# Self attention of a decoder layer: the causal mask moved from TensorE into VectorE's maximum, and three steps reordered

### What is the reference?

```python
# x: (16, 256, 512), ctx: (16, 256, 512), float32
def attn(x):                       # 16 heads of 32
    xn = layernorm(x) * gamma + beta
    q, k, v = heads(xn @ Wq + bq), heads(xn @ Wk + bk), heads(xn @ Wv + bv)
    q, k = apply_rope(q), apply_rope(k)
    scores = einsum('bhid,bhjd->bhij', q, k) / sqrt(32)
    scores = scores * tril + (1 - tril) * -1e9
    out = einsum('bhij,bhjd->bhid', softmax(scores), v)
    return x + out.reshape(B, L, D) @ Wo + bo

x = layernorm(x + attn(x))
x = layernorm(x + cross_attention(x, ctx))     # 16 heads of 64, |i - j| <= 128
x = layernorm(x + ffn(x))                      # top 2 of 8 experts, FF 2048
```

### Which lines change?

The mask matmuls and their two bf16 tiles go. A mask tile of 128 x 256 in SBUF is made once. VectorE now does one fused operation per head and row tile in place of one reduction per two heads and row tile: it writes minus (scores plus mask) to the probabilities' tile in SBUF and the minimum of it, the negative maximum, to negmax. ScalarE's exponentials read that tile in place of PSUM, head by head, and the next group's S waits for the maxima in place of the exponentials. In the lists, the third group's reciprocals ("rec", 2) on VectorE stand right behind the first maxima of the last group; ("nturn", 3) stands ahead of ("nval", 0) on TensorE and VectorE, and on ScalarE directly behind ("nturn", 2); on GpSimd ("nproj", 3) stands ahead of ("ohi", 1).

```diff
 PE1 = (...
-       + [("S", 3), ("nturn", 0), ("nturn", 1), ("V", 2), ("R", 2), ("nturn", 2), ("nval", 0), ("nturn", 3)] + turns_of(3))
+       + [("S", 3), ("nturn", 0), ("nturn", 1), ("V", 2), ("R", 2), ("nturn", 2), ("nturn", 3), ("nval", 0)] + turns_of(3))
 DVE1 = (...
-        + parts_of(3, 0) + [("nturn", 0), ("nturn", 1)] + parts_of(3, 2) + [("rec", 2), ("V", 2), ("R", 2), ("nturn", 2), ("nval", 0), ("nturn", 3)]
+        + parts_of(3, 0) + [("rec", 2), ("nturn", 0), ("nturn", 1)] + parts_of(3, 2) + [("V", 2), ("R", 2), ("nturn", 2), ("nturn", 3), ("nval", 0)]
         + turns_of(3) + [("rec", 3)])
 ACT1 = (...
-        + [("nturn", 0), ("nturn", 1)] + parts_of(3, 0, 1) + [("V", 2), ("nturn", 2)] + parts_of(3, 2) + [("ohi", 2)] + parts_of(3, 3)
-        + [("nturn", 3)] + turns_of(3))
+        + [("nturn", 0), ("nturn", 1)] + parts_of(3, 0, 1) + [("V", 2), ("nturn", 2), ("nturn", 3)] + parts_of(3, 2) + [("ohi", 2)] + parts_of(3, 3)
+        + turns_of(3))
 POOL1 = [("base",), ("pohi", 3), ("split", 0), ("split", 1), ("nstat", 2), ("nproj", 0), ("pstat",), ("ohi", 0), ("nproj", 1), ("nproj", 2),
-         ("ohi", 1), ("nproj", 3), ("ohi", 2)]
+         ("nproj", 3), ("ohi", 1), ("ohi", 2)]
...
-        identb = sb("a_identb", [P, P], BF16)
-        causal = sb("a_causal", [P, P], BF16)
+        mask = sb("a_mask", [P, L])
...
-                        act.wait_ge(s["max_ready"], 2 * (QUADS * b + g) + j // 2 + 1)
+                        act.wait_ge(s["max_ready"], 4 * (QUADS * b + g) + j + 1)
                         for t in range(T):
-                            last = act.activation(probs[:, j, S_COL[t]], S_ps[:, j, S_COL[t]], ACT.Exp, bias=negmax[:, t, j:j + 1],
+                            last = act.activation(probs[:, j, S_COL[t]], probs[:, j, S_COL[t]], ACT.Exp, scale=-1.0, bias=negmax[:, t, j:j + 1],
                                                   accum_out=sums[:, g % 2, t, j:j + 1])
...
-                        g, j = step[1:]
-                        dve.wait_ge(s["s_ready"], QUADS * b + g + 1)
-                        for t in range(T):
-                            last = dve.tensor_reduce(negmax[:, t, j:j + 2], S_ps[:, j:j + 2, S_COL[t]], AX.X, ALU.max, negate=True)
-                        last.then_inc(s["max_ready"], 1)
+                        g = step[1]
+                        stand(dve, s["s_ready"], QUADS * b + g + 1, s["stood"])
+                        for j in range(step[2], step[2] + 2):
+                            for t in range(T):
+                                last = dve.tensor_tensor_reduce(probs[:, j, S_COL[t]], S_ps[:, j, S_COL[t]], mask[:, L - P * (t + 1):L], -1.0, -MASKED,
+                                                                ALU.add, ALU.min, negmax[:, t, j:j + 1])
+                            last.then_inc(s["max_ready"], 1)
...
-                            stand(pe, s["exp_done"], 4 * (QUADS * b + g), s["stood"])
+                            stand(pe, s["max_ready"], 4 * (QUADS * b + g), s["stood"])
                         for t in range(T):
                             for n3, (a, c) in enumerate(((qkh, qkh), (qkh, qkl), (qkl, qkh))):
                                 for j in range(4):
                                     h = slice(j * D1, (j + 1) * D1)
-                                    pe.matmul(S_ps[:, j, S_COL[t]], a[0][h, g, t * P:(t + 1) * P], c[1][h, g, 0:P * (t + 1)],
-                                              start=t == 0 and n3 == 0, stop=False)
-                        for j in range(4):
-                            last = pe.matmul(S_ps[:, j, P:3 * P], identb[:, :], causal[:, :].unsqueeze(1).to_broadcast([P, 2, P]),
-                                             start=False, stop=True)
+                                    last = pe.matmul(S_ps[:, j, S_COL[t]], a[0][h, g, t * P:(t + 1) * P], c[1][h, g, 0:P * (t + 1)],
+                                                     start=t == 0 and n3 == 0, stop=t == 1 and n3 == 2)
```

More of the change, by code:

```diff
@@ L255, in _ @@
                 pool.memset(ident[:, :], 0.0).then_inc(made, 1)
-                pool.memset(identb[:, :], 0.0).then_inc(made, 1)
-                pool.memset(causal[:, :], 0.0).then_inc(made, 1)
+                pool.memset(mask[:, :], 0.0).then_inc(made, 1)
                 pool.memset(half[:, :], -0.5)
-                pool.wait_ge(made, 3)
+                pool.wait_ge(made, 2)
                 pool.affine_select(ident[:, :], ident[:, :], [[-1, P]], ALU.not_equal, 1.0, base=0, channel_multiplier=1)
-                pool.affine_select(identb[:, :], identb[:, :], [[-1, P]], ALU.not_equal, 1.0, base=0, channel_multiplier=1)
-                pool.affine_select(causal[:, :], causal[:, :], [[-1, P]], ALU.is_ge, MASKED, base=0, channel_multiplier=1)
+                pool.affine_select(mask[:, P:L], mask[:, P:L], [[-1, P]], ALU.is_ge, MASKED, base=0, channel_multiplier=1)
             @block.vector
```

### Where does the old version spend its time?

How to read it: one execution, slowest core, us unless ns; L and a number is a source line. 1 busy time by engine, 2 the same in 40 slices (tenths; PEclk the granted TensorE clock), 3 DMA queues, 4 the chain that set the end, 5 groups by cost and what they waited for, 6 DMA issues and landing times. The chain is left out here.

```text
span 3491.9 us, 70772 instructions
## 1 busy us (share of the span) xinstructions
PE 3330.0 (95%) x23479; PEld 2973.4 (85%) x23479; DVE 1815.4 (52%) x3800; ACT 1710.9 (49%) x4428; POOL 1249.8 (36%) x1747
## 2 busy tenths in 40 slices
PE   5999999997999999999999689999999999999997
PEld 3888888876898899899988589899998889988987
DVE  4777777775665666566666432422224442334232
ACT  2666666665665666566665442422224442334331
POOL 3556655552444444444444301111112122122121
PEclk8999999998999999999999899999999999999999
DMA  2010110031110110101110131311123441414321
GB/s 86 25 36 30 36 36 31 29 115 61 43 42 30 36 42 30 42 30 36 42 42 18 50 128 54 138 54 54 54 84 114 150 148 50 150 54 147 116 82 39
DMA packets 97811, 225.86 MB, mean 65 GB/s; under 512 B 7777, under 2 KB 8033, under 8 KB 97761
## 3 DMA queue, kind: packets, MB, share of 16 engines
q1 hardware_dynamic: 83936, 174.89, 14.3%
q0 software_dynamic: 13824, 50.34, 4.0%
HBM read 165.40 MB, written 59.80 MB: 64 GB/s over the span
## 5 line engine op out<-in xcount | busy, mean ns | idle before, releaser
L1595 ACT ACTIVATE e_hf<-e_H,e_b1cur 128x256 f32<-128x256 f32 x512 | 214.6, 471 | 903.9 <-PE e_H L50 903.3
L48 PE MATMUL e_H<-e_xh,e_w1h 128*128 128x256 f32 x2048 | 580.7, 284 | 26.5 <-DVE e_w1l L1652 13.5
L1658 DVE TENSOR_TENSOR e_hl<-e_hf,e_hh 128x512 fp32r<-128x512 f32 x256 | 165.8, 689 | 836.7 <-ACT e_hh L1601 836.7
L50 PE MATMUL e_H<-e_xh,e_w1l 128*128 128x256 f32 x2048 | 580.3, 283 | 0.0
L49 PE MATMUL e_H<-e_xl,e_w1h 128*128 128x256 f32 x2048 | 580.3, 283 | 0.0
L48 PEld LDWEIGHTS e_H<-e_xh,e_w1h 128*128 128x128 f32 x2048 | 393.5, 192 | 34.3 <-issue 15.9
L48 PE MATMUL e_Y<-e_w2h,e_hh 128*128 128x512 f32 x1024 | 401.5, 392 | 3.7 <-DVE e_hl L1658 3.2
L49 PE MATMUL e_Y<-e_w2l,e_hh 128*128 128x512 f32 x1024 | 401.1, 392 | 0.0
L50 PE MATMUL e_Y<-e_w2h,e_hl 128*128 128x512 f32 x1024 | 399.3, 390 | 0.0
L49 PEld LDWEIGHTS e_H<-e_xl,e_w1h 128*128 128x128 f32 x2048 | 393.6, 192 | 4.6
L50 PEld LDWEIGHTS e_H<-e_xh,e_w1l 128*128 128x128 f32 x2048 | 393.5, 192 | 0.0
(11 more groups left out here) (216 smaller groups left out, 8450.3 us busy)
## 6 DMA issues: line engine op xcount, KB each, us to landing
e_raw<-in_L_ffn_W_dram SPq DMA_DIRECT2D x64, 1024.0 KB, 7.6
e_xraw<-x2T SPq DMA_DIRECT2D x32, 512.0 KB, 3.3
e_acc<-x POOLq DMA_DIRECT2D x32, 512.0 KB, 4.2
x<-e_acc POOLq DMA_DIRECT2D x32, 512.0 KB, 3.1
out_dram<-e_res POOLq DMA_DIRECT2D x32, 512.0 KB, 3.2
a_xs<-in_x_dram SPq DMA_DIRECT2D x17, 512.0 KB, 3.4
x<-c_acc SPq DMA_DIRECT2D x17, 512.0 KB, 2.8
x2T<-c_outT SPq DMA_DIRECT2D x17, 512.0 KB, 2.9
```

The source lines that it names most:

```text
L48: pe.matmul(out, sh, mh, start=first, stop=False)
L50: return pe.matmul(out, sl, mh, start=False, stop=last)
L1595: last = act.activation(hf[j][:, a, :], H_ps[2 * (c % 2) + j][:, a * L:(a + 1) * L], ACT.Gelu, bias=b1cur[:, FT * c + 2 * j + a:FT * c + 2 ...
L1658: dve.tensor_tensor(hl[c % 2][:, 2 * j:2 * j + 2, :], hf[j][:, :, :], fp(hh[c % 2][:, 2 * j:2 * j + 2, :]), ALU.subtract).then_inc(s["h_lo ...
```

### How fast was the old version?

| | |
|---|---|
| time, median of 3 (lowest, highest) | 3497.17 us (3495.66, 3498.07) |
| profiled execution, its own time | 3493.61 us |
| span of the profile | 3491.9 us |
| busy over the span: PE, PEld, DVE, ACT, POOL | 95%, 85%, 52%, 49%, 36% |
| stretch 335 to 470 us: PE, DVE, ACT, POOL busy | 129.40, 105.53, 87.92, 78.58 us of 135 |
| the same: granted TensorE clock | 1.00 |
| stretch 740 to 875 us (end of self attention, start of cross attention): PE, DVE, ACT busy | 107.17, 87.48, 79.30 us of 135 |

### What did the forecast say?

TensorE was taken to set the pace in self attention, busy 129.4 of each 135 us. Three masks at 0.45 us plus 0.5 us of qkl wait save 1.85 us a batch, 29 over 16: 3468 us, 8 in 10 between 3446 and 3481.

### Faster or slower?

New time over old: 1.0062, so slower.

The changed kernel took 3518.57 us (median of 4, 3516.19 to 3520.56) against 3496.41 us before: ratio 1.0062, 95% interval 1.0050 to 1.0074. It is 22 us slower, where 3468 us was forecast.

The account below looks back on a forecast made before the run.

Parts of the forecast that it names:

- the forecast's terms: Per batch of self attention: three masks at 0.45 us and the qkl wait of 0.5 us go, 1.85 us in all.
- mask savings: TensorE, each group: four mask matmuls go, 0.45 us; kept in three groups a batch, lost in the last quarter.
- The bank's change of user: Last quarter: the values projection takes the bank of the third group's V and ends about 0.6 us later than before.
- merely moved: VectorE's chain ahead of the values projection's bank: keeps all its work, with the third group's reciprocals only at another place.
- The fused maximum's own cost: VectorE: 0.42 us for 256 columns, 0.29 for 128; 0.15 to 0.2 us more per pair of heads than 1.01 us.
- The wait for qkl in front of the scores: TensorE, from the second batch on: about 7 of 12.3 us of waiting would go, 0.5 us a batch.
- ScalarE's exponentials: ScalarE: same number of elements, read from SBUF, with near 1 us of slack by estimate.
- The saving of all three terms together: Self attention: mask matmuls 29 us, reciprocal waits 22.5 and qkl about 7, put at 57 us, or 3440 us; not all expected.
- The way to a slower kernel: Every group: longer maxima hold TensorE as in the last, 0.3 us times 64, no mask gain, 3516 us; slower 0.02.

### Why was the prediction wrong?

The forecast was 3468 us, 28 us faster; the kernel became 22 us slower. The main cause of the loss: in the last quarter of each batch, between the last group's scores and the values projection, TensorE waits 2.02 us (before 1.38 us), and there its clock falls to the lower level, in 12 of 15 batches, at 1.4 us a fall, 17 us in all. Filling 1.15 us of these waits with 12 useless transposes took the time from 3518.57 to 3497.25 us; putting the values projection back in front of the last query/key transposes, which removes the 1.15 us wait, gave 3479.43 us.

The clock is not the whole distance from the forecast, though. Of the 50 us between forecast and result the falls are 17. The other 33 us stand in every batch, fall or not: it takes 46.43 us, where the forecast's terms (1.85 us off 46.21) make 44.36. Of these 2.07 us, 1.17 are mask savings that did not come in the first three quarters (34.79 to 34.61 us in place of 33.44), and 0.90 are lost in the last quarter (11.82 us, where 10.92 was forecast). So the kernel would not have been faster without a fall either: with the wait filled it took 3497.25 against 3495.14 us.

Point by point:

- **The clock was not in the sum.** The forecast took every wait at its own length. But a wait also decided at which clock the work behind it ran: the values projection took 4.35 us in place of 2.89. This step was missing, and it is 17 of the 22 us by which the kernel became slower. The Trainium skill ("TensorE: Matmul & The Clock Gate", section "What's actually happening") says that the array's clock is gated to one of two levels by how busy TensorE has been lately; the trace agrees, with a granted clock of 1.00 up to 535 us and 0.50 from 536 to 538 us, and matmuls of 0.39 and 0.63 us.
- **The bank's change of user was seen, but under-sized.** The forecast said that the values projection, now behind the last transposes, takes over the PSUM bank of the third group's V (probabilities times values), has to wait until VectorE has read V out of it, and starts 0.6 us later. It started 1.38 us later (7.52 against 6.14 us behind the scores). The missing part is one row: the copy of the reciprocals, merely moved according to the forecast, took 1.26 us at its new place and 0.29 us at the old. From its start to that of VectorE's next instruction it is 1.18 us (531.12 to 532.30) in place of 0.41 (522.46 to 522.87), so VectorE's chain up to the reading of V is 0.77 us longer. That is nearly all of the 0.90 us lost in the last quarter; the rest is a slip in the sum, which set the projection's 0.6 us later end against the 0.45 us of transposes that no longer follow it and dropped the 0.15 between them. The new place lies beside a GpSimd instruction that ends at 532.23; the copy ends at 532.38. With the reciprocals put back at their old place it took 0.29 us again. The Trainium skill ("SBUF — State Buffer", section "Who interferes with whom") says that a VectorE copy in a two-port mode and a GpSimd instruction exclude each other for a whole instruction; the trace agrees, as the copy ends only 0.15 us behind GpSimd's instruction, while a reciprocal of the same shape, tried in the copy's place, took 1752 to 1755 ns beside GpSimd or not.
- **The mask matmuls were worth 0.18 us a batch and not 3 x 0.45 us.** This term was mis-sized by 1.17 us a batch, 19 us over 16. In front of a projection the mask matmuls' slot was 0.37 us (483.47 to 483.84 in the kernel before), not 0.45. Of the three quarters that were to keep it, only the third did (10.37 to 10.03 us). In the first TensorE then waited 0.2 to 0.3 us for zl, VectorE's low part of the next input (11.25 to 11.37 or 11.44 us). That wait belongs to the swapped steps: with the projection back in front of the transposes, or with the mask moved alone, it is absent and the quarter takes 11.03 and 10.97 us. In the second its output product took 5.90 us to the next step in place of 5.68, since in both kernels the step starts 0.2 us behind a sum of VectorE, and that sum ended 6.56 us behind the scores' start in place of 6.62. VectorE is busy for only 78% of the stretch, yet at both places TensorE waited for it.
- **The fused maximum's own cost was right:** 0.42 us for 256 columns and 0.285 for 128 (forecast 0.42 and 0.29), 1.11 us for two heads in place of 0.94, or 0.17 us more.
- **The wait for qkl in front of the scores** (VectorE's low parts of the transposed queries and keys) **did go**, all but the first batch's, as forecast, and ScalarE's exponentials stayed off the path: TensorE waited for them for 1.7 us in the whole of self attention, 5.0 before.
- **The saving of all three terms together** was put at 57 us; the terms (29, 22.5 and 7 us) make 58. The forecast didn't use it.
- **The way to a slower kernel was named with 3516 us, near the measured time, but not by what happened.** It had the longer maxima holding TensorE in each group without any gain from the mask. The batches without a fall disprove that: with the mask moved alone they take 45.93 us against 46.21, and that kernel's whole loss (3513.08 us) comes with its falls.

What stays open: with the mask moved alone the fall follows the longer wait for the reciprocals (2.00 against 1.38 us), but it was not tried to fill that wait; that the waits are the cause is shown only for the changed kernel. Why 10, 12 or 13 of 15 batches fall at nearly the same waits is not known either, nor what GpSimd's new list is worth by itself.

### What carries over to other kernels?

When work is taken off a busy TensorE, look where it will wait instead: here about 2 us of waits close together cost another 1.4 to 1.55 us through the clock in most batches, and a kernel can lose by them more than the removed work was worth. When steps are reordered in a ring of buffers, list for each step whose buffer it takes and what frees it; one swapped pair made the difference between 3479 and 3518 us, 17 of these 39 us by the clock. Before moving a small VectorE copy, see what GpSimd does at the new place.

### What did the runs show of the hardware?

- Useless transposes in an idle stretch kept the clock up: 12 more, 16 in a row in 1.8 us or about 0.11 us each, and the clock stayed at 1.00 from 200 to 740 us where it had fallen in 12 batches. The Trainium skill ("TensorE: Matmul & The Clock Gate", section "Part 4: PE-mode transpose") says that transposes don't count as TensorE being busy in the way matmuls do; here the measurement decides, and in this kernel's float32 transposes against an identity the filling worked.
- Kernels with nearly the same waits (2.00 to 2.03 us) had falls in 10, 12 and 13 of 15 batches, so one program mixes batches of 45.75 and of 47.3 us. Kernels with 0.84 to 1.38 us of waits at that place had none. In the changed kernel 12 falls follow each other at 47.8 us, the length of a batch with a fall.
- A VectorE copy of 256 columns took 293 ns, or up to 1277 ns beside GpSimd's arithmetic; a reciprocal of 256 columns took 1.75 us, beside GpSimd or not.
